# Four stores of a fused graph stage issued from ScalarE's queue in place of SyncE's

**Trace summary.** One profiled execution on the slowest core, in us unless ns is written; L12 is line 12 of the kernel. 1 busy time (PEld: TensorE's weight loads), 2 busy tenths in 40 slices (PEclk: granted clock), 3 DMA queues, 4 the chain that ended last, 5 costly groups with the idle time before them and its releaser, 6 DMA issues. The chain is left out here.

```text
span 10486.4 us, 127924 instructions
## 1 busy us (share of the span) xinstructions
PE 5384.5 (51%) x23101; PEld 4424.6 (42%) x23101; DVE 6691.0 (64%) x16290; ACT 4207.3 (40%) x10018; POOL 6851.9 (65%) x6787
## 2 busy tenths in 40 slices
PE   4220046654445556444457777776666656662222
PEld 1000035553334444222256666666666644552222
DVE  5767755556876766555566666666999944553333
ACT  1668834442235555444433333333555523331111
POOL 1767757776753333677777777776555567777777
PEclk9999987775567777555555555555666666665555
DMA  3000034442234444222211111111232244442222
GB/s 128 8 22 7 7 94 126 126 126 64 51 73 96 98 95 97 69 69 71 72 27 27 28 27 28 27 27 36 97 99 99 92 123 137 136 138 70 62 60 51
DMA packets 902118, 757.18 MB, mean 72 GB/s; under 512 B 553764, under 2 KB 644715, under 8 KB 898635
## 3 DMA queue, kind: packets, MB, share of 16 engines
q1 hardware_dynamic: 701356, 576.43, 18.5%
q0 software_dynamic: 200704, 180.15, 8.9%
HBM read 471.18 MB, written 296.54 MB: 73 GB/s over the span
## 5 line engine op out<-in xcount | busy, mean ns | idle before, releaser
L2547 DVE CUSTOM_DVE_ANT_0 att_junk<-bank,att_away 128x512 f32<-128x512 f32 x1568 | 973.5, 686 | 117.5 <-PE bank L2710 101.5
L1044 POOL DMA_INDIRECT ga_ends<-x_tab,ga_src_i x392 | 388.4, 991 | 809.0 <-PE bank L1968 424.9
L995 PE MATMUL bank<-att_payload,att_match 128*128 128x68 f32 x3136 | 632.6, 388 | 195.2 <-issue 97.7
L995 PEld LDWEIGHTS bank<-att_payload,att_match 128*128 128x128 f32 x3136 | 620.1, 303 | 233.1 <-issue 233.1
L471 POOL DMA_INDIRECT half_sorted<-ka_out_row,ka_put_i x392 | 397.6, 1014 | 283.3 <-ACT ka_put_i L604 168.8
L1044 POOL DMA_INDIRECT gb_ends<-h_tab,gb_src_i x392 | 432.4, 1103 | 149.2 <-issue 118.5
L674 POOL DMA_INDIRECT edges<-kb_out_row,kb_put_i x392 | 423.4, 1080 | 154.3 <-issue 122.1
L1482 POOL DMA_INDIRECT x_tab<-mb_run,mb_put_i x392 | 400.8, 1022 | 146.3 <-issue 100.6
L1044 POOL DMA_INDIRECT sa_ends<-x_tab,sa_dst_i x392 | 392.3, 1001 | 152.7 <-issue 132.8
L3551 PE MATMUL bank<-ident,sb_pay 128*65 128x128 f32 x392 | 109.5, 434 | 740.8 <-DVE sb_pay L3438 740.8
L1044 POOL DMA_INDIRECT ma_ends<-in_x,ma_src_i x392 | 379.2, 967 | 156.7 <-issue 134.2
(11 more groups left out here) (505 smaller groups left out, 20193.5 us busy)
## 6 DMA issues: line engine op xcount, KB each, us to landing
da_agg<-attn_tab SPq DMA_DIRECT2D x98, 288.0 KB, 2.9
attn_tab<-ka_attn_start SPq DMA_DIRECT2D x24, 1152.0 KB, 30.2
x_tab<-ma_wide SPq DMA_DIRECT2D x98, 260.0 KB
ma_xn<-in_x SPq DMA_DIRECT2D x98, 256.0 KB, 3.2
h_tab<-ma_n_out SPq DMA_DIRECT2D x98, 256.0 KB, 2.1
ga_same<-same_next SPq DMA_DIRECT2D x98, 256.0 KB
ga_xn<-x_tab SPq DMA_DIRECT2D x98, 256.0 KB
attn_x<-ga_n_out SPq DMA_DIRECT2D x98, 256.0 KB, 2.1
```

What stands on the lines that cost most here:

```text
L995: ins = self.nc.tensor.matmul(bank[:, u * w:(u + 1) * w], self.match[s][:, t, u * P:(u + 1) * P], self.payload[s][:, t, :], start=(t == 0) ...
L1044: nc.gpsimd.indirect_dma_start(dst, None, table, bass.IndirectOffsetOnAxis(ap=index[:, q:q + 1], axis=0)).then_inc(sem, 16)
L2547: ins = nc.vector.tensor_tensor_reduce(junk[h % 2][:, q, :], logit_t[h % 2][:], away[s][:, q, :], 1.0, -2.0 * BIG, ALU.subtract, ALU.max, ...
```

**Timings so far.**

| | before |
|---|---|
| median of 3 runs | 10492.75 us |
| the profiled execution, its own time | 10488.15 us |
| its span in the profile | 10486.4 us |
| busy over the span: TensorE, VectorE, ScalarE, GpSimd | 51%, 64%, 40%, 65% |
| busy in the stage changed (8381 to 9395 us, 1014 us): GpSimd | 739.67 us |
| in the same stretch: TensorE, VectorE, ScalarE | 642.43, 508.49, 309.00 us |
| in the same stretch: share of the DMA engines, rate | 45%, 133 GB/s |
| GpSimd waiting for the copied indices, 8600 to 9300 us | 13.3 us in 34 waits |

**Task.**

```python
def _wsage_conv(x, src, dst, ew, lin_w, lin_b, W):
    n = x.shape[0]
    w = _segment_softmax(ew, dst, n)
    h = x @ lin_w.T + lin_b
    msg = w[:, None] * h[src]
    agg = jax.ops.segment_sum(msg, dst, num_segments=n)
    cnt = jax.ops.segment_sum(jnp.ones_like(w), dst, num_segments=n)
    agg = agg / jnp.maximum(cnt, 1.0)[:, None]
    return agg @ W
...
h = _wsage_conv(x, src, dst, ew, lin1_w, lin1_b, W1)
h = jax.nn.relu(h)
out = _wsage_conv(h, src, dst, ew, lin2_w, lin2_b, W2)
...
x = _layernorm(x + _L3_gnn_ref(x, edge_index, edge_weight, ...))
```

**Patch.** In `sage_first` the four stores leave SyncE's queue and are issued by ScalarE, each behind an operation of ScalarE: `keep_x` of block n+1 behind the copy of its share, `store` of block n behind the relu of block n+1, `store_h` of block n+1 and the nodes' store of block n behind the squares of block n+1. The waits that a store needs stand in front of it as before. SyncE keeps the two loads.

```diff
@@ -3061,44 +3061,15 @@
                     hold(sp, ph.passed)
                 sp.dma_start(flat(xn[s][:]), table_rows(st["x3_tab"], first_node(st, n))).then_inc(x_in[s], 16)
 
-            def keep_x(n, i, s):
-                sp.wait_ge(gathered[s], 128 * (i + 1))
-                hold(sp, ph.passed)
-                run = st["x3_run"][bass.ds(back(n) * P, P)].rearrange("p (t w) -> p t w", t=G)
-                sp.dma_start(run, ends[s][:, :, 0, :]).then_inc(x_kept[s], 16)
-
-            def store(n, i, s):
-                sp.wait_ge(finished, n + 1)
-                hold(sp, ph.passed)
-                sp.dma_start(run_rows(st["h2_tab"], back(n)), flat(out[s][:])).then_inc(stored[s], 16)
-
-            def store_h(n, i, s):
-                sp.wait_ge(h_copied, n + 1)
-                if not there(n + 1, CHUNKS):
-                    sp.wait_ge(h_stored[0], 16 * (i + 1))
-                hold(sp, ph.passed)
-                sp.dma_start(table_rows(st["h2_tab"], first_node(st, n) + RUN), flat(h_out[s][:])
-                             ).then_inc(h_stored[s], 16)
-
             def step(n, i, s, first, last):
                 if there(n + 2, BLOCKS):
                     load_x(*ahead(n, i, s, 2))
                     load_same(*ahead(n, i, s, 2))
-                if there(n + 1, BLOCKS):
-                    keep_x(*ahead(n, i, s, 1))
-                store_h(n, i, s)
-                store(n, i, s)
-                node.store(sp, dest, n, i, s)
 
             for s in (0, 1):
                 load_x(s, 0, s)
                 load_same(s, 0, s)
-            keep_x(0, 0, 0)
             over_pairs(sp, BLOCKS, step)
-            for s in (0, 1):
-                for sem in (x_kept, stored, h_stored):
-                    sp.wait_ge(sem[s], 16 * (BLOCKS // 2))
-            node.all_stored(sp)
 
         @block.gpsimd
         def _(pool):
@@ -3193,6 +3164,25 @@
         def _(act):
             act.preload_act_table_set("sqrt_and_others")
 
+            def keep_x(n, i, s):
+                act.wait_ge(gathered[s], 128 * (i + 1))
+                hold(act, ph.passed)
+                run = st["x3_run"][bass.ds(back(n) * P, P)].rearrange("p (t w) -> p t w", t=G)
+                act.dma_start(run, ends[s][:, :, 0, :]).then_inc(x_kept[s], 16)
+
+            def store(n, i, s):
+                act.wait_ge(finished, n + 1)
+                hold(act, ph.passed)
+                act.dma_start(run_rows(st["h2_tab"], back(n)), flat(out[s][:])).then_inc(stored[s], 16)
+
+            def store_h(n, i, s):
+                act.wait_ge(h_copied, n + 1)
+                if not there(n + 1, CHUNKS):
+                    act.wait_ge(h_stored[0], 16 * (i + 1))
+                hold(act, ph.passed)
+                act.dma_start(table_rows(st["h2_tab"], first_node(st, n) + RUN), flat(h_out[s][:])
+                             ).then_inc(h_stored[s], 16)
+
             def index(n, i, s):
                 if not fresh(n):
                     act.wait_ge(gathered[s], 128 * i)
@@ -3246,12 +3236,17 @@
                 if more:
                     node.copy(act, n + 1, node_turn)
                     put_share(*ahead(n, i, s, 1))
+                    keep_x(*ahead(n, i, s, 1))
                 n_root(n)
                 soften(n, i, s)
                 if more:
                     n_relu(n + 1)
+                store(n, i, s)
+                if more:
                     n_keep(*ahead(n, i, s, 1))
                     n_squares(*ahead(n, i, s, 1))
+                    store_h(*ahead(n, i, s, 1))
+                node.store(act, dest, n, i, s)
 
             for s in (0, 1):
                 index(s, 0, s)
@@ -3260,7 +3255,13 @@
             n_relu(0)
             n_keep(0, 0, 0)
             n_squares(0, 0, 0)
+            keep_x(0, 0, 0)
+            store_h(0, 0, 0)
             over_pairs(act, BLOCKS, step)
+            for s in (0, 1):
+                for sem in (x_kept, stored, h_stored):
+                    act.wait_ge(sem[s], 16 * (BLOCKS // 2))
+            node.all_stored(act)
 
         @block.tensor
         def _(pe):
```

**Outcome.** Change in run time: +0.88%.

The kernel after took 10580.89 us (median of 8 runs, 10574.58 to 10590.14) against 10489.26 us of the kernel before on the same chip: ratio 1.0088, 95% interval 1.0077 to 1.0099. It is 92 us slower.

What follows compares the result with a forecast made beforehand. GpSimd's gathers and a level ring over two blocks bound the stage; two issues add 1.0 to 1.2 us to that ring, half per block, 49 to 59 us over 98 blocks: 10546 us predicted, range 10505 to 10600.

Steps and rivals of the forecast that it cites:

- Two rings are level: In the stage, GpSimd's own work (10.2 us a block) and a ring over two blocks (also 10.2 a block) bound equally.
- Any addition to the second counts in full: Ring over two blocks: 1.0 to 1.2 us added lengthens a block by half of that, over 98 blocks.
- the step from index copy to gather: On the ring over two blocks, the next gather starts 0.24 us after ScalarE's index copy ends.
- The issues put 1.0 to 1.2 us on the ring: Two store issues between squares and index copy, about 0.6 us each, lengthen the ring over two blocks by 1.0 to 1.2.
- They cost 49 to 59 us by themselves: The two issues between squares and index copy lengthen the 98 blocks by 49 to 59 us.
- the forecast's rule: Time added between squares and index copy lengthens each of 98 blocks by half of it.
- in the shadow of the squares: Rival: ScalarE issues both stores during the squares, index copy slips under 0.3 us, 10485 us; within 0.2% had chance 0.14.
- issue them faster than SyncE: Counter-term: a store issue may be shorter on ScalarE than SyncE's 0.35 to 0.40 us; no size or chance of its own.
- may lengthen the ring a little more: Hidden and result stores move to when the last gathers land, perhaps lengthening the ring over two blocks; no size given.
- The other two stores stand where ScalarE waits anyway and should cost little: The other two stores, issued where ScalarE waits for TensorE, should cost little; no figure given.

**Why the prediction was right on the direction and short on the size.**

Forecast was a kernel 49 to 59 us slower, with 10546 us as the likeliest time and 10505 to 10600 as the range. It took 10580.89 us, inside the range, 92 us more than before and 35 us above the likeliest time.

**Main cause.** ScalarE issues the two node stores (the hidden rows and the result rows, 256 KB each) between its squares and the index copies that allow the next gathers, and their bytes move just as the block's last gathers are being served. Both lie on a ring over two blocks: last gather lands, VectorE weighs, TensorE and VectorE work, ScalarE squares and copies indices, GpSimd gathers again. Last gather's end to the first gather it allows went from 10.94 to 12.92 us. The ring closes over two blocks, so a block takes half of the sum of that time and the eight gathers, in any kernel: (10.94 + 10.18) / 2 = 10.56 before and (12.92 + 10.12) / 2 = 11.52 after, times 98 is 94 us; the stage grew by 92.2. Of the 1.98 us by which the ring grew, 1.16 lie between squares and index copy and 0.94 in the landing. GpSimd stood over 0.4 us ahead of a block's first gather in 10 of 86 blocks before and in 72 after. That the placement is the cause, not ScalarE's queue as such, is shown: with all four stores on ScalarE but the node stores behind the relu, where ScalarE waits for TensorE, the kernel took 10489.11 us against 10487.80 before (ratio 1.0001, 0.9992 to 1.0011).

**Two rings are level: right, partly by luck. Any addition to the second counts in full: not so.** The forecast had 10.2 us a block for both rings and 10.35 for the stage, from a stretch that is not the stage's. Measured are 10.18 + 0.30 = 10.48 us for GpSimd's own, 10.56 for the ring over two blocks, and 10.52 for the stage. The forecast took the gather after the index copy for the first of the next block. It is the eighth of the same block; the first starts 1.25 us later. So the forecast cut its ring one gather too early at both ends, and the step from index copy to gather takes at least 0.91 us, not 0.24. The level was still there: in the kernel before that step took 0.97 us in the median block, 0.06 us from its minimum. But its mean was 1.35 us, so other blocks had slack. The wait shown before that eighth gather was no wait for the copy: its 0.31 us of idle are those of any other gather.

**The issues put 1.0 to 1.2 us on the ring: right. They cost 49 to 59 us by themselves: not so, only together with early bytes.** Squares to index copy went from 0.55 to 1.71 us. Putting the same two stores behind the index copies took 54.8 us off the stage. But the term does not stand alone: two one-row stores in that place, which put 0.87 us on the ring and brought no early bytes, would have cost 43 us by the forecast's rule and cost 10.8, since gathers that end later against the loads land sooner (2.47 to 2.16 us) and slack between index copy and gather shrank (1.32 to 1.11). With the node stores' bytes at the early time, on SyncE, the same one-row stores cost 24.1. That the sum came near is in part luck: a term too large by itself stood in for bytes that had no size.

**ScalarE might hand the stores over in the shadow of the squares, or issue them faster than SyncE: neither.** The index copy slipped by 1.16 us, not by under 0.3, and an issue took 0.34 to 0.36 us against 0.33 to 0.40 on SyncE.

**The stores' bytes "may lengthen the ring a little more": the step that failed.** It was named and given no size. The landing went from 2.45 to 3.39 us, nearly as much as the issues added. With the issues off the ring and only the bytes early, the kernel took 10532.23 against 10492.32 us (ratio 1.0039, 1.0024 to 1.0053), 37.4 us in the stage. The 54.8 above are what is left of the 92.2, by that split; the two are not independent costs, as the one-row stores show.

**Time, or a second queue?** Time for the larger part of what the bytes cost alone. With the two stores on SyncE's own queue ahead of its loads, as early as in the kernel after and with no second queue, the kernel took 10516.79 against 10484.28 us, 31.3 us in the stage; its loads start 1.2 us later for it. With the stores behind the loads, about 1.3 us later, the stage grew by 7.9 us and the kernel's time by 10, which its interval does not tell from no change (ratio 1.0008, 0.9998 to 1.0018). Behind the wait for the next gathers they stand in the kernel before. The Trainium skill (DMA: Bandwidth & Descriptors, Issuing engines are not separate DMA queues) says that the queues of SyncE, ScalarE and GpSimd share the same 16 DMA engines and that issuing from several saves only the time of issuing; 31.3 us with the early bytes on SyncE's queue and 37.4 with them on ScalarE's agree, though the stores do not stand at quite the same moment in the two.

**The other two stores stand where ScalarE waits anyway and should cost little: the cost right, the reason only for one of them.** With only those two on ScalarE the kernel took 10506.05 against 10492.32 us (ratio 1.0012, 1.0003 to 1.0022), 5.8 us of it in the stage. But the store of the gathered rows has to wait for the gathers to land, and ScalarE's root behind it now waits with it, 303.4 us in 92 blocks, where it had no such wait before. It cost little: the time from weighing to squares hardly moved in the kernel after (6.29 to 6.34 us).

**What stays open.** Early bytes on SyncE together with the small one-row stores on ScalarE gave 55.4 of the 92.2 us. Of the other 37, about 14 follow from the longer issues of full stores (1.71 against 1.42 us from squares to copy, half of 0.29 times 98). The last 23 lie between the second queue at work beside the first, the loads, which start 1.2 us later in that kernel, and the other two stores; no run separates them. That the landing is late because the gathers share the engines with the bytes rests on the order in time and on the length of the waits; the packets themselves were not followed.

**What to carry to other kernels.**

A DMA issue on ScalarE was an operation of about 0.6 us in that engine's queue: place it where the engine waits for another one anyway, not between the last operation of a ring and the small one that lets the next transfer start. Moving a store also moves its bytes in time; look at which latency-bound transfer is then in flight, for what its landing releases may be on the critical ring. What is added to one step of a ring can come back from the others, so a price read off the step alone is only an estimate: here 0.87 us more on the ring cost 10.8 us in place of 43. And count the instructions of a block before naming the one that a row shows: which buffer index it reads tells which it is.

**What the runs showed of the hardware.**

- An issue on ScalarE takes as long as on SyncE: 0.34 to 0.36 us for 256 KB (0.33 to 0.40 on SyncE), and two in a row stand 0.60 us apart. An issue of one 512-byte row took 0.23 us. Squares that run for 0.63 us hid little of them: the index copy slipped by 1.16 us for two.
- Stores of 4 bytes from each of 128 partitions are far dearer than their bytes: with two of them a block the DMA engines were 84% busy (47% before), and the time was 434 us over the kernel before, while two stores of one 512-byte row in the same place took 17.
- From the end of the index copy to the start of a gather that waits for it 0.90 to 0.97 us pass; between two gathers with nothing to wait for, 0.30.
- The same last gather of a block landed between 1.8 and 4.5 us after its end in the kernel after, and between 1.8 and 2.95 us in the kernel before. In the kernel before it landed after 2.69 us where it ended less than 1.5 us behind the squares, near the start of SyncE's loads, and after 2.14 where it ended more than 2.0 us behind them.
